# Graph output and last expert layer: one stage or two

**Profiler page.** The page is one execution under the profiler, slowest core; times in us unless marked ns, Lnnn a source line. Parts: engine busy times, 40 slices in busy tenths (PEclk is TensorE's granted clock), DMA queues, the critical chain, the costliest instruction groups (busy, mean ns, idle before and its releaser), DMA issues. The chain is left out here.

```text
span 2599.3 us, 36092 instructions
## 1 busy us (share of the span) xinstructions
PE 2080.0 (80%) x10849; PEld 1284.4 (49%) x10850; DVE 1574.2 (61%) x2490; ACT 949.7 (37%) x1768; POOL 769.7 (30%) x707
## 2 busy tenths in 40 slices
PE   4888888888885564999976287999999999733997
PEld 1444444444442554777742233777345876332554
DVE  1289999999995168233338666776584774145211
ACT  3744444444441221455530122665004663010111
POOL 3166766767662000444454000000000000001333
PEclk7989898899887755899989588999999999856999
DMA  3555545445444330677644312100002001153884
GB/s 127 168 137 139 134 135 136 134 135 137 136 135 103 121 117 0 214 261 259 227 121 136 119 47 66 67 20 1 19 36 72 26 14 42 57 182 97 225 224 92
DMA packets 206221, 300.26 MB, mean 116 GB/s; under 512 B 114695, under 2 KB 126674, under 8 KB 202038
## 3 DMA queue, kind: packets, MB, share of 16 engines
q0 software_dynamic: 98272, 142.08, 19.5%
q1 hardware_dynamic: 107862, 157.06, 19.2%
HBM read 243.72 MB, written 54.96 MB: 115 GB/s over the span
## 5 line engine op out<-in xcount | busy, mean ns | idle before, releaser
L565 POOL DMA_INDIRECT p_s<-node_table,p_srci x320 | 460.4, 1439 | 146.1 <-issue 74.2
L1956 PE MATMUL g_psO<-g_h,g_ring 125*125 125x257 f32 x1600 | 373.1, 388 | 20.2 <-DVE g_ring L2088 10.9
L1956 PEld LDWEIGHTS g_psO<-g_h,g_ring 125*125 125x125 f32 x1600 | 297.2, 190 | 92.8 <-DVE g_stage L2082 26.5
L700 PE MATMUL p_psW<-e_w,p_hid 64*125 64x512 f32 x640 | 270.3, 665 | 74.9 <-ACT p_w L585 50.8
L585 ACT ACTIVATE p_w<-p_psW 125x512 f32<-125x512 f32 x320 | 188.9, 590 | 360.4 <-PE p_psW L700 272.7
L708 PE MATMUL p_psM<-p_msg,p_to 125*32 125x384 f32 x648 | 281.8, 589 | 30.9 <-DVE p_msg L627 19.4
L627 DVE TENSOR_TENSOR p_msg<-p_w,p_s 125x1536 f32<-125x1536 f32 x160 | 273.5, 1750 | 0.0
L712 PE MATMUL p_psM<-p_msg,p_to 125*32 125x256 f32 x648 | 242.3, 462 | 0.0
L711 PE MATMUL p_psM<-p_msg,p_to 125*32 125x256 f32 x648 | 233.8, 449 | 0.0
L710 PE MATMUL p_psM<-p_msg,p_to 125*32 125x256 f32 x648 | 218.6, 471 | 0.0
L590 ACT ACTIVATE p_of<-e_node_ids,e_rise 125x314 bf16<-125x314 f16 x320 | 177.1, 554 | 8.8 <-PE p_psC L717 6.9
(11 more groups left out here) (342 smaller groups left out, 3748.7 us busy)
## 6 DMA issues: line engine op xcount, KB each, us to landing
p_ring<-in_L_ffn_weights SPq DMA_DIRECT2D x32, 1025.0 KB
slot_rows<-p_y POOLq DMA_DIRECT2D x70, 256.0 KB
p_w1s<-in_L_ffn_w SPq DMA_DIRECT2D x16, 1024.0 KB
p_w2s<-in_L_ffn_w SPq DMA_DIRECT2D x16, 1024.0 KB
hidden<-p_h SPq DMA_DIRECT2D x40, 250.0 KB, 3.2
p_hid<-hidden SPq DMA_DIRECT2D x160, 62.5 KB
g_rb<-receiver_rows SPq DMA_DIRECT2D x16, 610.4 KB
p_x<-x SPq DMA_DIRECT2D x3, 2500.0 KB
```

Source lines behind the costliest of these rows:

```text
L565: pool.indirect_dma_start(s[:, b, c, :, :].rearrange("p k u -> p (k u)"), None, node_table, bass.IndirectOffsetOnAxis(ap=srci[:, b, c:c + ...
L700: nc.tensor.matmul(psW[c % 2][0:P, :], hid[part, b, c // 2, :], w4[part, :], start=True, stop=True)\
L1956: last = nc.tensor.matmul(psO[0:P, j, 0:HW], ring[:, i % RING, j * P:(j + 1) * P], h[:, s, hd, :], start=s == 0, stop=s == T - 1)
```

**Starting point.**

| what | value |
|---|---|
| median of 3 runs | 2605.75 us |
| profiled execution, its own time | 2601.14 us |
| its span | 2599.3 us |
| mean granted TensorE clock | 0.873 |
| TensorE busy | 2080.0 us (80%) |
| VectorE busy | 1574.2 us (61%) |
| clock in 2200 to 2250, 2250 to 2300, 2300 to 2350, 2350 to 2400 us | 1.00, 0.61, 0.50, 0.59 |
| TensorE busy in 2450 to 2500 us (four experts) | 46.59 us |

**Task.**

```python
# end of the attention layers: g is [1250, 1024]
x3 = x2 + g @ fcW + fcb                     # 1024 -> 512
# last expert layer
inp = (x3 - mean) / sqrt(var + 1e-5)        # by row
aff = softmax(inp @ gate_weight)            # 16 experts
# each expert takes the 156 rows with the largest aff[:, e]
out = x3; out[rows_e] += aff[rows_e, e] * (gelu(inp[rows_e] @ w1[e] + b1[e]) @ w2[e] + b2[e])
```

**Change tried.** The two stages become one, `last_layers`: after a tile's output product VectorE adds it to the input, takes that tile's statistics and normalises it, and TensorE turns it and makes its gate product between the output products of later tiles. `x3` is not stored as such; the sums go to `out`, and the normalised rows to memory, by tile. The output product has two PSUM banks. The first four experts' first weights are asked for ahead of the output, their second weights after its last product, into the room of the attention's buffers. Gathers run five experts ahead in place of three, with the same four buffers. In the edge stage the table holds the number of windows and a count that starts at zero or above, in place of an end and a difference that may be negative.

```diff
# edge stage, TensorE (VectorE alike, with window + t in its body)
-                        window = row(pe, g, 0, most=WINS - 1)
-                        end = row(pe, g, 1, least=1, most=WINS)
-                        off = row(pe, g, 2, least=-WINS)
+                        spread = row(pe, g, 1, least=1, most=WINS)
+                        passed = row(pe, g, 2)
...
-                        with pe.If(end > window + 1):
-                            with pe.Fori(window + 1, end) as t:
-                                pe.wait_ge(to_more, t + off)
+                        with pe.If(spread > 1):
+                            with pe.Fori(1, spread) as t:
+                                pe.wait_ge(to_more, passed + t)
# last stage
-        ps = ctx.enter_context(nc.psum_tensor("p7_ps", [128, 4, 512], F32))
+        psO = pb("psO", [128, 2, 512])
-        w2s = sb("w2s", [128, W, KH, D])
+        w2s = g_a[:, 0:W * KH * D].rearrange("p (u k n) -> p u k n", u=W, k=KH)
# SyncE
+                sp.dma_start(xs, x.rearrange("(t p) d -> p t d", p=P)).then_inc(x_in, 16)
+                sp.dma_start(row[:], fc_bias.partition_broadcast(P)).then_inc(x_in, 16)
                 sp.dma_start(wg[:], gate_w.rearrange("(k p) e -> p k e", p=128)).then_inc(wg_in, 16)
+                for u in range(W):
+                    load_up(u, u)
+                for t in range(T):
+                    sp.wait_ge(summed, t + 1)
+                    sp.dma_start(out[t * P:(t + 1) * P, :], xs[:, t, :]).then_inc(stored, 16)
+                    sp.wait_ge(inp_ok, t + 1)
+                    sp.dma_start(rows_dram[t * P:(t + 1) * P, :], inp[:, t, :]).then_inc(stored, 16)
+                sp.wait_ge(made, T)
+                for u in range(W):
+                    load_down(u, u)
# GpSimd
-                for e in range(W - 1):
+                for e in range(W + 1):
                     gather(e)
                 for e in range(NE):
-                    if e + W - 1 < NE:
-                        gather(e + W - 1)
+                    if e + W + 1 < NE:
+                        gather(e + W + 1)
# VectorE
+                for t in range(T):
+                    nc.vector.tensor_tensor(xs[:, t, :], xs[:, t, :], row[:], ALU.add).then_inc(biased, 1)
+                for t in range(T):
+                    v.wait_ge(made, t + 1)
...
+                    nc.vector.tensor_tensor(xs[:, t, :], xs[:, t, :], psO[0:P, t % 2, :], ALU.add).then_inc(summed, 1)
+                    v.wait_ge(summed, t + 1)
+                    n = tick(nc.vector.bn_stats(stats[:, t, :], xs[:, t, :]))
+                    tick.wait(n)
+                    nc.vector.bn_aggr(mv[:, t, :], stats[:, t, :]).then_inc(stats_ok, 1)
+                    v.wait_ge(std_ok, t + 1)
+                    n = tick(nc.vector.reciprocal(rstd[:, t:t + 1], std[:, t:t + 1]))
+                    tick.wait(n)
+                    nc.vector.tensor_scalar(inp[:, t, :], xs[:, t, :], mv[:, t, 0:1], rstd[:, t:t + 1],
+                                            ALU.subtract, ALU.mult).then_inc(inp_ok, 1)
# TensorE
+                output_rows(0)
...
+                for t in range(1, T):
+                    output_rows(t)
+                    if t >= 2:
+                        logits(t - 2)
+                    turn_rows(t - 1)
+                logits(T - 2)
+                turn_rows(T - 1)
+                logits(T - 1)
```

More of the change, by code:

```diff
@@ L300, in _ @@
                 tick.wait(n)
-                n_window = tick(nc.vector.tensor_scalar(tabi[:, 0:1], ext[:, 0:1], WIN_BITS, None, ALU.arith_shift_right))
+                tick(nc.vector.tensor_scalar(tabi[:, 0:1], ext[:, 0:1], WIN_BITS, None, ALU.arith_shift_right))
                 n = tick(nc.vector.tensor_tensor(span[:], ext[:, 1:2], ext[:, 0:1], ALU.subtract))
@@ L306, in _ @@
                 nc.vector.tensor_copy(length[:], span[:]).then_inc(len_ok, 1)
-                tick.wait(n_window)
-                n_window = tick(nc.vector.tensor_copy(tab[:, 0:1], tabi[:, 0:1]))
                 v.wait_ge(cum_mm, 1)
-                n = tick(nc.vector.tensor_copy(tab[:, 3:4], psN[0:G, :]))
-                tick.wait(n_window)
+                tick(nc.vector.tensor_scalar(tab[:, 1:2], length[:], 1.0, None, ALU.add))
+                n = tick(nc.vector.tensor_copy(tab[:, 2:3], psN[0:G, :]))
                 tick.wait(n)
[L313 to L316, removed]
+                n = tick(nc.vector.tensor_scalar(tab[:, 3:4], length[:], tab[:, 2:3], 1.0, ALU.add, ALU.add))
                 tick.wait(n)
@@ L658, in body @@
                         window = row(v, g, 0, most=WINS - 1)
-                        end = row(v, g, 1, least=1, most=WINS)
-                        off = row(v, g, 2, least=-WINS)
+                        spread = row(v, g, 1, least=1, most=WINS)
+                        passed = row(v, g, 2)
                         flushes = row(v, g, 3, least=1, most=G * WINS)
@@ L663, in body @@
                             v.wait_ge(flushed, g)
-                        with v.If(end > window + 1):
-                            with v.Fori(window + 1, end) as t:
-                                further(t, t + off, g)
+                        with v.If(window + spread > window + 1):
+                            with v.Fori(1, spread) as t:
+                                further(nc.s_assert_within(
+                                    window + t, 1, WINS - 1, skip_runtime_bounds_check_because="window + spread - 1 "
+                                    "is the window of the group's largest receiver less its shift, below WINS"),
+                                        passed + t, g)
                         v.wait_ge(summed, g + 1)
@@ L742, in body @@
                         numbers(b, b, counted)
-                        with pe.If(end > window + 1):
-                            with pe.Fori(window + 1, end) as t:
-                                pe.wait_ge(to_more, t + off)
-                                pe.wait_ge(flushed_more, t + off)
+                        with pe.If(spread > 1):
+                            with pe.Fori(1, spread) as t:
+                                pe.wait_ge(to_more, passed + t)
+                                pe.wait_ge(flushed_more, passed + t)
                                 sums(2, b, summed_more)
@@ L2144, in graph_layers @@
-def graph_layers(nc, x, counts, w1, as1, ad1, b1, w2, as2, ad2, b2, fcw, fcb, sender_rows, receiver_rows, x_new):
+def graph_layers(nc, a, b, x, counts, w1, as1, ad1, b1, w2, as2, ad2, b2, fcw, sender_rows, receiver_rows):
     KL = HEADS * HC_GAT // 128
     DH = HEADS * HC_GAT
-    with (nc.sbuf_tensor("g_a", [128, KL * N], F32) as a, nc.sbuf_tensor("g_b", [128, KL * N], F32) as b,
-          nc.sbuf_tensor("g_cnt", [P, T, N], U16) as cnt, nc.sbuf_tensor("g_far", [P, T, N], BF16) as far,
+    with (nc.sbuf_tensor("g_cnt", [P, T, N], U16) as cnt, nc.sbuf_tensor("g_far", [P, T, N], BF16) as far,
@@ L2152, in graph_layers @@
           nc.sbuf_tensor("g_wa", [128, KL, 2, HEADS], F32) as wa):
-        def view(room, k, n, at=0):
-            return room[:, at:at + k * n].rearrange("p (k n) -> p k n", k=k)
         graph_setup(nc, x, counts, view(a, KD, N), cnt, far, w1, view(a, KD, DH, at=KD * N), as1, ad1, wa[:, 0:KD, :, :])
@@ L2162, in graph_layers, with view, last_layers @@
                             b[:, KL * D:KL * D + HALF])
-        graph_output(nc, view(a, KL, N), view(b, KL, D), fcb, x, x_new)
-def chosen_experts(nc, queue, x, gate_w, w1, b1, w2, b2, rows_dram, out):
+def view(room, k, n, at=0):
+    return room[:, at:at + k * n].rearrange("p (k n) -> p k n", k=k)
+def last_layers(nc, queue, g_a, g_b, x, fc_bias, gate_w, w1, b1, w2, b2, rows_dram, out):
     NE, H = 16, 512
@@ L2175, in chosen_experts @@
     TURNS = NE // W
+    KL = HEADS * HC_GAT // 128
     ctx = ExitStack()
@@ L2185, in sem @@
             return nc.alloc_semaphore("p8_" + name)
-        xs = sb("x", [P, T, D])
+        gt = view(g_a, KL, N)
+        fcw = view(g_b, KL, D)
+        xs = view(g_b, T, D, at=KL * D)[0:P]
+        row = sb("row", [P, D])
         inp = sb("inp", [P, T, D])
@@ L2209, in chosen_experts @@
         w1s = sb("w1s", [128, W, KD, H])
-        w2s = sb("w2s", [128, W, KH, D])
+        w2s = g_a[:, 0:W * KH * D].rearrange("p (u k n) -> p u k n", u=W, k=KH)
         b1s = sb("b1s", [128, W, KH])
         b2s = sb("b2s", [CH, W, D])
-        xg = sb("xg", [CH, W, 2, D])
+        xg = g_b[0:CH, 0:W * 2 * D].rearrange("p (u c n) -> p u c n", u=W, c=2)
         xgt = sb("xgt", [128, 2, KD, CAP_E])
@@ L2220, in chosen_experts @@
         psY = pb("psY", [128, 2, 512])
-        norm = Norm(nc, ctx, "p8_norm", T, eps[:])
-        x_in = sem("x_in")
+        psO = pb("psO", [128, 2, 512])
+        stats = sb("stats", [P, T, 6])
+        mv = sb("mv", [P, T, 2])
+        std = sb("std", [P, T])
+        rstd = sb("rstd", [P, T])
+        x_in = sem("x_in")
+        made = sem("made")
+        biased = sem("biased")
```

(88 more changed lines are left out.)

**Predicted.** The prediction took output and normalisation stages in series, joined through memory, and expert turns waiting for gathered rows as the bounds. It summed 2605.75 - 20 - 7 to about 2579 us, range 2564 to 2593.

**After the run.** New time over old: 0.9824, so faster.

| what | before | after |
|---|---|---|
| median (4 runs each) | 2607.36 us | 2561.43 us |
| ratio after to before | | 0.9824, 95% interval 0.9801 to 0.9846 |
| profiled execution, its own time | 2601.14 us | 2562.78 us |
| its span | 2599.3 us | 2560.8 us |
| output starts, to softmax begins | 2186.40 to 2321.30: 134.9 us | 2188.46 to 2296.48: 108.0 us |

The medians differ by 45.9 us and the spans by 38.5. The spans divide: 26.9 us between the output's start and the softmax, nothing in the choice of rows, 13.7 in the experts, less 2.1 by which the output starts later. The other 7.5 us are spread between executions: the profiled one of before is 6.2 us under its median, that of after 1.4 over.

A forecast was written before the change was run, and what follows sets the result against it.

The forecast's parts named there:

- both mechanisms: Output to softmax: store, reload and separate normalisation removed, 20 us gained; expert stage: gathers with more lead, 7 us gained.
- I count 7 us gained: Expert stage: turns wait 9.8 us in all for gathered rows; about two experts more of lead gains 7 us.
- The join, "20 us": Output's start to softmax: one joined stage would have the softmax begin at 2301 us, 20 us before 2321.
- The low clock at the restart: Joined stage: TensorE idles from about 2201 until tile 0 is normalised, then restarts at low clock, costing 3 us.
- The clock as the way to slower: Eight output tiles: TensorE, broken up by stall and short turns, stays at half clock, adding 55 us: 2634 us; slower 0.04.
- Weights and edge stage at nothing: Weights were not on the path; the edge stage's register work was given 0, with 3 us either way.
- The base: Whole kernel: the sum started from 2605.75 us before subtracting the gains of 20 and 7 us.

**Why the prediction was wrong in size.**

The direction and both mechanisms held; 2579 us was forecast, 2561.43 measured, under the lower bound of 2564. The change gains in two places that add. Joining the stages takes 27 us out of the way from the output's start to the softmax (134.9 to 108.0), and gathers five ahead take 13.7 out of the experts, counted from the second expert's turn to the last addition (204.3 to 190.6). Each was measured without the other: with two stages and five gathers the expert stage took 191.2 us in place of 205.7; with joined stages and three gathers it took 203.3, while the way to the softmax stayed at 108.0.

- **"I count 7 us gained" in the experts** is the step that failed most: 13.7 was measured. It read one row, 9.8 us of waits for gathered rows, and discounted it without a reason. The wait over the whole stage was 10.7 us and fell to 1.1. What follows a wait came on top: the 512 first products cost 2.3 us less, and six turns 1.3 us less on the chain. The waits of before had one cause. A gather three ahead is issued behind the additions of the expert before: VectorE's two operations, GpSimd's issues and 8.2 to 8.8 us of landing come to 13.0 us, more than the 11.69 that TensorE takes for an expert. Why only every second turn had to wait, no run shows. With two more experts of lead only the 1.1 us at the start stay exposed; with five gathers and two stages TensorE was busy for 170.00 of 170 us.
- **The join, "20 us"**, was 24.8 on the clock of the two profiled executions (softmax at 2321.30 and 2296.48), though the output started 2.1 us later. The load was put too low (bias in 24 us behind the request, 27.7 measured), what follows too high: turns and gate products between output tiles 12 us in place of 10.2 (from 2226.60 to 2291.76, less eight times 6.87), 3 us for a low clock at the restart that the chain does not show, the last tile 7 us in place of 4.7.
- **The low clock at the restart** was paid where it cost nothing: TensorE's second output tile waited 18.3 us for the gate weights, ran at the low clock in 9.49 us, and was still done before the first tile was normalised. The prediction had TensorE idle from 2201 us, behind two tiles.
- **The clock as the way to slower** did not come: the prediction's strongest rival had TensorE, broken up by short turns, at half clock through eight tiles, for 55 us more; it kept 1.00 through 64 us of them. The clock worked for the change. In the kernel before, turns and gate products on their own ran at half clock, 2.41 us a tile, and between output products they took 1.25. With all output products first and these behind them, the clock fell to half again after some 3 us of them, stayed there for 17 us of unbroken work, and the way to the softmax took 115.6 us. So of the 27 us, 7.6 come from putting the small products between large ones. The other 19 are a balance: the 37 us of store, reload and separate normalisation between the last sum and the first turn (2259.55 to 2296.46) are gone, and against them the last output product ended 92.6 us behind the output's start in that run, in place of 72.4, since fewer tiles' products were made by the first sum. That is 37 less 20; the other 2 lie around the turns and gate products.
- **Weights and edge stage at nothing** held for the edge stage: the edge part alone measured 1.0010 (0.9997 to 1.0022). It did not hold for the weights: with them asked for behind the last output product, the bias came 3.6 us sooner, the softmax 3.6 us sooner, and no expert waited. So the early request accounts for the load's 27.7 us in place of 24.
- **The base** took the rest. The sum started from a median of 2605.75 us with terms read in an execution of 2601.14. With both terms as traced, 24.8 and 13.7, it would have read 2567 us, inside the range; 5.8 us more are spread between executions. That spread lies ahead of the output, which started anywhere from 2186 to 2202 us in eight profiled executions, with the stages ahead unchanged or, by the run of the edge part alone, no faster. From the output's start to the end of the span the kernel before took 412.9 us and the kernel after 372.3, and 372.5 in an execution that started its output 14 us later. The medians differ by 45.9 us in the first comparison and by 38.7 in a second one (ratio 0.9840, 0.9820 to 0.9860). The range left no room for this spread.

**What to carry to other kernels.**

Small products that stand alone are to be priced at the clock they get: put between large ones they cost half here, so interleaving gains even where one engine does both in turn. A lead in gathers is long enough when issue, queueing behind other work of the same engine and landing fit in it; work that out as a time (13 us against 11.69 here), and count what follows a wait too, not only the wait. Where a joined stage begins by waiting for a load, ask for nothing large on the same queue behind it that is not needed soon (3.6 us here), and count what the engines could have done meanwhile: here TensorE had one tile's product done by the first sum, before the change four.

**What the hardware showed.**

- TensorE's clock stayed at half while the records show it busy without a gap: 17.00 of 17 us with 85 small products at 0.50, against 64.00 of 64 at 1.00 where large products stood between. The Trainium skill (TensorE: Matmul & The Clock Gate, Part 1) says that a hardware block sets the clock to one of two levels by how busy the engine has been. The two levels agree with 0.50 and 1.00 here; but the records show the engine equally busy in both stretches, and the measurement decides.
- The load of the input, on 125 partitions, keeps the DMA engines busy for a third of the time, at 117 GB/s. Two stretches of the kernel after, first with the input and the bias and then with weights on 128 partitions behind them (last two figures: DMA share, GB/s):

```profile
2189.00:2204.00 15.00, 9.46 (x16) 3.52 (x14) 0.00 (x0) 0.00 (x0) 0.85 (x5) 0.73 0.32 117
2204.00:2216.00 12.00, 0.00 (x0) 0.00 (x0) 0.00 (x0) 0.00 (x0) 0.00 (x0) 0.50 0.85 206
```

The Trainium skill (DMA: Bandwidth & Descriptors, Why a DMA increments its semaphore by 16 and not by 1) says that a transfer is spread over the largest number of engines, up to 16, that divides the slowest dimension of both its sides. By that page 125 partitions would go on 5 of 16 engines, an estimate of 0.31; the trace agrees, with 0.32. That the load would be shorter in another shape was not tried.
